# First attention: both weighing halves of a pair together, then the turn's first-pass matmuls

### Which function is being tuned?

```python
dot = jnp.einsum('bhdt,bhds->bhts', q, k) / math.sqrt(HEAD_DIM)
dot = mask * dot - (1.0 - mask) * NEG
amap = jax.nn.softmax(dot, axis=-1) * mask
out = jnp.einsum('bhts,bhds->bhdt', amap, v)
```

### What does the change do?

In turns 1 to 6 TensorE issues both halves of the weighing right after `pass2`, and then all first-pass matmuls of the turn. Their number in each turn, the buffers and the waits of each operation stay as they are.

```diff
                     if one and tile == 2:
                         project_v(b.plus(1), int(two))
-                    for part in range(3):
-                        for _ in range(turn[part]):
-                            pass1(b.plus(1), done)
-                            done += 1
-                        if part < 2:
-                            weigh(b, tile - 1, part)
+                    for part in range(2):
+                        weigh(b, tile - 1, part)
+                    for _ in range(sum(turn)):
+                        pass1(b.plus(1), done)
+                        done += 1
                 pass2(b, 7)
```

### What does the profiler show before the change?

One profiled execution on the slowest core, in us unless ns is written; L12 is line 12 of the kernel. 1 busy time (PEld: TensorE's weight loads), 2 busy tenths in 40 slices (PEclk: granted clock), 3 DMA queues, 4 the chain that ended last, 5 costly groups with the idle time before them and its releaser, 6 DMA issues. The chain is left out here.

```text
span 1357.3 us, 23226 instructions
## 1 busy us (share of the span) xinstructions
PE 1203.0 (89%) x7415; PEld 825.5 (61%) x7422; DVE 941.5 (69%) x1784; ACT 588.2 (43%) x905; POOL 320.4 (24%) x467
## 2 busy tenths in 40 slices
PE   3799999999895999999999956999999999996665
PEld 1444444444443766677667735888888888885343
DVE  5778787878865664455454446777877877785897
ACT  4354545454543342222322234544544444543564
POOL 4123232322200000000000013333433433341661
PEclk9899999999996999999999967999999999999898
DMA  7111111111201211000000030000000000000000
GB/s 250 43 36 49 38 48 36 48 38 47 71 1 44 85 35 45 1 1 0 0 0 0 1 96 29 5 8 5 4 8 4 4 4 8 0 1 1 8 23 31
DMA packets 33478, 39.26 MB, mean 29 GB/s; under 512 B 8560, under 2 KB 29424, under 8 KB 32880
## 3 DMA queue, kind: packets, MB, share of 16 engines
q1 hardware_dynamic: 33424, 38.57, 9.2%
HBM read 24.64 MB, written 2.10 MB: 20 GB/s over the span
## 5 line engine op out<-in xcount | busy, mean ns | idle before, releaser
L553 ACT ACTIVATE a_probs<-a_p 128x1024 f32<-128x1024 f32 x128 | 130.9, 1023 | 179.5 <-PE a_p L263 179.5
L419 DVE TENSOR_REDUCE a_mx<-a_p 128x2 f32<-128x512 f32 x256 | 170.3, 684 | 43.9 <-PE a_p L244 43.1
L1665 POOL TENSOR_SCALAR c_ms<-c_ssq 128x4 f32<-128x4 f32 x80 | 16.4, 205 | 648.7 <-DVE c_ssq L1416 648.7
L279 PE MATMUL a_pv<-a_probs,a_vst 128*32 128x256 f32 x1024 | 155.0, 394 | 0.8 <-issue 0.7
L284 PE MATMUL a_pv<-a_probs,a_sum_cols 128*32 128x256 f32 x1024 | 155.0, 394 | 0.0
L981 DVE TENSOR_TENSOR m_sg<-m_sg,m_u 128x512 f32<-128x512 f32 x68 | 46.7, 687 | 147.7 <-PE m_u L790 139.9
L244 PE MATMUL a_p<-a_kst,a_qst 128*128 128x512 f32 x256 | 124.0, 500 | 21.3 <-DVE a_mx L419 9.8
L1080 ACT ACTIVATE m_sg<-m_g 128x512 f32<-128x512 f32 x68 | 40.7, 599 | 215.5 <-PE m_g L790 215.4
L263 PEld LDWEIGHTS a_p<-a_qst,a_kst 128*128 128x128 f32 x512 | 73.8, 193 | 50.3 <-issue 40.1
L263 PE MATMUL a_p<-a_qst,a_kst 128*128 128x256 f32 x512 | 92.3, 303 | 12.4 <-ACT a_qst L546 12.4
L244 PEld LDWEIGHTS a_p<-a_kst,a_qst 128*128 128x128 f32 x256 | 49.0, 196 | 87.6 <-issue 61.9
(11 more groups left out here) (245 smaller groups left out, 2988.6 us busy)
## 6 DMA issues: line engine op xcount, KB each, us to landing
stage<-in_mix_w_dram SPq DMA_DIRECT2D x17, 384.0 KB, 3.1
a_krep<-a_split SPq DMA_DIRECT2D x180, 32.0 KB, 1.9
a_qrep<-a_split SPq DMA_DIRECT2D x180, 32.0 KB, 1.8
stage<-in_att_w_dram SPq DMA_DIRECT2D x10, 512.0 KB, 4.2
a_bit_f<-in_bit_w_dram SPq DMA_DIRECT2D x1, 3072.0 KB, 10.2
x<-in_x_dram SPq DMA_DIRECT2D x4, 512.0 KB, 7.5
a_maskb<-in_mask_dram SPq DMA_DIRECT2D x1, 2048.0 KB, 7.2
a_ctx<-in_ctx_dram SPq DMA_DIRECT2D x16, 128.0 KB, 2.1
```

The costliest lines, as they stand in the source:

```text
L279: nc.tensor.matmul(pv[32 * g:32 * g + 32, 0:D], vst[b.parity][:, c, GH * g + j, :], probs[tile % 2][:, k, c, :], **flags)
L419: nc.vector.tensor_reduce(mx[:, tc, head:head + 2], p1[pair][:].rearrange("p (h s) -> p h s", h=2), AX.X, ALU.max).then_inc(s["mx_done"], 1)
L553: nc.scalar.activation(probs[tile % 2][:].rearrange("p k c t -> p (k c t)"), p2[tile % 2][:], ACT.Exp).then_inc(s["exp_done"], 1)
```

### What were the times without the change?

| what | value |
|---|---|
| time, median of 3 runs | 1357.39 us (1357.07 to 1358.57) |
| span of the profiled execution | 1357.3 us |
| TensorE matmul busy, whole span | 1203.0 us (89%) |
| VectorE busy, whole span | 941.5 us (69%) |
| ScalarE busy, whole span | 588.2 us (43%) |
| TensorE busy from 50 to 300 us (first attention) | 234.74 of 250 us |
| VectorE busy from 50 to 300 us | 198.96 of 250 us |
| granted TensorE clock from 50 to 300 us | 0.99 of full speed |

### What was expected?

The prediction took TensorE to bound the kernel: +0.5 us in three turns, -0.2 in two and +0.4 in the first make +1.5 us a batch, times fifteen 23 us, giving 1379 us, with a range of 1362 to 1393.

### Did it help?

The kernel now needs 1.3% more time.

| | before | after |
|---|---|---|
| median | 1357.98 us (1357.07 to 1358.6) | 1376.13 us (1374.21 to 1377.17) |
| ratio | | 1.0131, 95% interval 1.0117 to 1.0146 |
| span of the profiled execution | 1357.3 us | 1374.5 us |

The kernel became 18 us slower. The last second pass of the first attention starts at 403.97 us before and at 421.29 us after, and the next layer's first matmul at 415.52 and 432.84 us: 17.3 us later both times. All of the difference arises inside the first attention.

The account below looks back on a forecast made before the run.

Parts of the forecast that it names:

- the three late turns of three: Turns 4 to 6: 3.2 us each against 2.71, or +0.5, as the third matmul starts 1.28 us after the first.
- TensorE bounds the first attention: TensorE busy for 234.7 of the 250 us between 50 and 300 us, so any loss inside a turn reaches the end.
- the two turns of two: Turns 2 and 3, two first-pass matmuls each: no wait needed, -0.2 us each.
- the first turn: Turn 1: weighing first, accumulator free only at 255.58, TensorE idle from about 254.9, then the 1.28 us: an estimated +0.4 us.
- The sum of 1.5 us a batch: All turns of one batch of the first attention together: +1.5 us.
- the factor of fifteen, 23 us: First attention: the +1.5 us a batch taken times fifteen batches, 23 us in all.
- The opposite case: Switches save 0.3 us in each of five turns, reductions hide behind the next second pass: about 1335 us; chance of faster 0.10.

### Why was the prediction right, and where its sizes were off?

In each batch TensorE runs six turns, numbered 1 to 6. A turn holds one tile of the second pass, both weighing halves of the tile before, and 3, 2, 2, 3, 3, 3 matmuls of the next batch's first pass; the change moved these behind the weighing. The main cause of the 18 us is that three first-pass matmuls in a row meet only two buffers: the third waits until VectorE has reduced the first. From 60 to 300 us, about ten batches, TensorE's waits for these reductions grew from 5.6 us in 10 waits to 20.5 us in 40, and the three late turns of three lost 1.35 us a batch. Two runs show the cause. With the reduction cut from 0.68 to 0.29 us (a maximum over a quarter of the columns) the changed order took 1344.07 us and the old one 1346.28 us, so the loss was gone. With the reduction untouched, but one of the three matmuls moved in front of the weighing in two of the four turns of three, the steady batch fell from 23.86 to 22.70 us and the kernel took 1357.37 us. (That it came level with the 1358.52 us before the change is due to one last batch of 22.83 us against 27.11; a steady batch took 22.45 before.) A second cause, half as large, is turn 1's wait for the accumulator, 0.82 us in every steady batch.

Point by point:

- That TensorE bounds the first attention, so that its waits go straight into the end: right. The batch grew by 1.4 us, and all of the 17.3 us stood at the end of this layer.
- That each of the three late turns of three would lose 0.5 us, since the third matmul starts 1.28 us after the first: they lost 0.38, 0.47 and 0.50 us, and this distance was 1.28 or 1.29 us in each. Right. (In turn 4 the wait shown is 0.39 instead of 0.55 us because its second matmul already started late: its weight load waited 0.22 us for a reduction that a reciprocal on VectorE had delayed. The third started no earlier for it.)
- That the two turns of two would gain 0.2 us each by fewer switches between the two kinds of matmul: they gained 0.32 each inside the changed kernel. Changed alone, though, they made the kernel slower (1363.87 us): their reductions then fell behind a reciprocal of 1.74 us, and the next turn waited 0.75 us. The gain of such a turn is not its own; it depends on what stands in front of the next reduction.
- That the first turn would lose 0.4 us, since the weighing now comes first and has to wait until ScalarE has copied the accumulator: the mechanism was right, the size too small. It lost 0.70 us, and with this turn alone put back the steady batch fell by 0.64 us. The prediction's own rows put the wait at about 0.7 us (from 254.9 to 255.58), and it gave no reason for taking 0.3 off; this turn had no switches to save, since its three matmuls already stood together.
- The sum of 1.5 us a batch met 1.41 measured, in part by luck: the first turn was taken 0.3 us too small and the gain of the two turns of two 0.24 us too small, and these cancel. The term that failed was the factor of fifteen, 23 us: not every batch is a steady one. In the last batch with a first pass VectorE delivers the keys late, behind the rounding of weights for the last layer. The old order waited there with the first pass at the head, 2.66 us, and then ran at a mean granted clock of 0.87 over 27 us; the new order has the weighing at the head and works through part of the wait. That batch went from 27.11 to 23.80 us. With turn 1 alone put back it took 26.55 us, so most of the regain is that turn's.
- The opposite case, that the reductions would hide behind the next second pass and saved switches worth 0.3 us a turn remain, did not come about: the third matmul needs its buffer before that second pass, not after it. The saving itself was real where no wait was left: with one of the three matmuls in front of the weighing, turn 6 took 3.24 us against 3.55 in the old order. With the short reduction the turns of three gained nothing, because the third matmul still started 0.88 us after the first; two matmuls need about 0.57 us (276.09 to 276.66 in the changed kernel), so by an estimate 0.3 us of waiting was left, as much as the switches save.

A third buffer for the first pass could not be tried beside the others. The Trainium skill, "PSUM — Partial Sum Buffer", section "Specifications (TRN2)", gives each partition eight banks of 512 fp32 values. The kernel declares two buffers of 512 columns for the first pass, two of 1024 for the second, and one of 512 each for the accumulator and for the rest: 4096 columns, all eight. No run here tried a third.

On the switches, the Trainium skill, "TensorEngine Tiling (Array Packing)", section "Key Properties", says that a change of tiling mode drains TensorE. The rows agree in direction, though they show no drain as such: two weighing halves (32-column tiles) together took 1.00 us, one between first-pass matmuls (128 columns) 0.57 us.

### What carries over to other kernels?

Before operations on the bounding engine are grouped by kind, count the buffers between it and its consumer: here alternation was what gave the consumer its time, and a group one longer than the buffers paid 0.39 to 0.55 us of waiting each time. Try grouping up to the number of buffers with the rest in front of other work; here two in a row after the weighing and one before it, in two of the four turns of three, took the batch from 23.86 to 22.70 us, with 22.45 in the old order. Check also what the new head of a turn waits for: in turn 1 that was the accumulator. When a saving per turn is multiplied by the number of batches, look at the first and the last batch apart, since other work runs there.

### What did the runs show of the hardware that was not expected?

The granted clock fell after one wait of 2.4 to 2.7 us and not after several shorter ones. Before the change TensorE stood idle for 2.66 us in the last batch with a first pass; the following weighing matmuls took 0.64 us instead of about 0.4, and the granted clock was 0.50, the lower of its two levels (1.2 GHz), from 371.4 to 376.4 us, and back at 1.00, the level of 2.4 GHz, from 377.4 us on. After the change the same place had two idle times of 0.86 and 0.74 us, and the clock stayed at 1.00 from 383.4 to 407 us. The other kernels agree: the three that kept the old first turn waited 2.65, 2.65 and 2.44 us there and fell to 0.50 within 2 us of the end of the wait; the two others with the weighing in front waited 0.86 us and then 0.70 and 0.53 us, and stayed at 1.00. From 60 to 340 us, with waits of up to 1.0 us, the mean was 1.00 before and after the change.

Part of the last batch's 3.3 us is therefore clock and not wait. An estimate from the rows before the change: the weighing of turn 1 took 1.87 us there (371.50 to 373.37) instead of 1.00, and turn 2, with no wait in it, 4.64 us instead of the 2.92 of a steady batch, together about 2.6 us at the lower clock.
